# First attention block: constants through TensorE ahead of the tokens, key parts in front of the first scores, the second queries and the first tile's split behind the maxima

**Trace summary.** One profiled execution on the slowest core, in us unless ns is written; L12 is line 12 of the kernel. 1 busy time (PEld: TensorE's weight loads), 2 busy tenths in 40 slices (PEclk: granted clock), 3 DMA queues, 4 the chain that ended last, 5 costly groups with the idle time before them and its releaser, 6 DMA issues. The chain is left out here.

```text
span 513.8 us, 14149 instructions; the slowest of 8 cores (509.2 to 513.8 us)
## 1 busy us (share of the span) xinstructions
PE 471.2 (92%) x5046; PEld 349.6 (68%) x5046; DVE 433.4 (84%) x913; ACT 433.7 (84%) x883; POOL 262.3 (51%) x244
## 2 busy tenths in 40 slices
PE   1898999999799999999988799999999999999973
PEld 1553444454578878888766578788878888887763
DVE  7788999975689999988968789989999998999652
ACT  4646898888789989999969989899999999988763
POOL 4506000033586664776626787556766766656500
PEclk9999999999899999999999999999999999999997
DMA  8539600000233420432430336312434232333200
GB/s 226 158 65 270 212 1 2 1 1 2 63 83 104 126 75 11 124 102 69 165 84 2 90 87 203 83 44 83 125 82 140 74 84 57 116 84 83 57 27 11
DMA packets 22996, 44.65 MB, mean 87 GB/s; under 512 B 4944, under 2 KB 7264, under 8 KB 22640
## 3 DMA queue, kind: packets, MB, share of 16 engines
q1 hardware_dynamic: 21728, 41.90, 28.8%
q0 software_dynamic: 480, 1.40, 0.8%
q10 hardware_dynamic: 720, 0.46, 0.4%
HBM read 19.23 MB, written 0.13 MB: 38 GB/s over the span
## 5 line engine op out<-in xcount | busy, mean ns | idle before, releaser
L1109 POOL TENSOR_TENSOR rotn<-rot,rnorm 128x512 f32<-128x512 f32 x82 | 84.9, 1046 | 44.8 <-ACT rnorm L1341 41.1
L1105 POOL TENSOR_TENSOR rot<-rot 128x512 f32<-128x512 f32 x40 | 51.1, 1278 | 62.8 <-DVE rot L1159 62.6
L772 ACT ACTIVATE prob<-ps_e 128x512 f32<-128x512 f32 x128 | 69.3, 597 | 6.2 <-PE ps_e L872 4.4
L696 DVE TENSOR_REDUCE part<-banks 128x2 f32<-128x1024 f32 x54 | 63.4, 1219 | 3.9 <-PE banks L822 3.0
L1361 ACT ACTIVATE kT<-turns,halves 128x512 f32<-128x512 f32 x84 | 53.5, 696 | 9.6 <-PE turns L1420 8.5
L1431 PE MATMUL banks<-w_hi,x_hi 128*128 128x512 f32 x120 | 56.7, 473 | 4.8 <-issue 4.3
L1159 DVE TENSOR_TENSOR rot<-banks,tab 128x256 f32<-128x256 f32 x156 | 57.9, 412 | 0.0
L1156 DVE TENSOR_TENSOR rot<-banks,tab 128x512 f32<-128x512 f32 x78 | 53.2, 682 | 4.3 <-POOL tab L1092 2.2
L1420 PE MATMUL turns<-ident,rotn 128*128 128x128 f32 x328 | 47.2, 276 | 6.2 <-POOL rotn L1109 3.8
L1098 POOL TENSOR_TENSOR rot<-rot 128x512 f32<-128x512 f32 x38 | 48.0, 1282 | 4.4 <-DVE rot L1159 4.4
L1431 PE MATMUL banks<-w_hi,x_lo 128*128 128x512 f32 x120 | 47.9, 399 | 0.0
(11 more groups left out here) (187 smaller groups left out, 1131.8 us busy)
## 6 DMA issues: line engine op xcount, KB each, us to landing
big<-big SPq DMA_DIRECT2D x120, 128.0 KB, 2.4
w_raw<-in_lqkv SPq DMA_DIRECT2D x18, 512.0 KB, 4.1
big<-big SPq DMA_DIRECT2D x80, 64.0 KB, 2.0
wo_sb<-in_lwo SPq DMA_DIRECT2D x6, 512.0 KB, 6.0
w_sb<-in_lw SPq DMA_DIRECT2D x6, 384.0 KB, 6.3
ks<-w_hi SPq DMA_DIRECT2D x6, 256.0 KB, 5.3
w_sb<-in_lw SPq DMA_DIRECT2D x6, 192.0 KB, 6.1
xin<-in_x_all SPq DMA_DIRECT2D x4, 256.0 KB, 5.1
```

Source lines behind the costliest of these rows:

```text
L696: dve.tensor_reduce(part[:, n % 2, i // CHUNK, :, i % CHUNK:i % CHUNK + 1], ps_s[:, u % SRING], AX.X, ALU.max).then_inc(v_max, 1)
L772: act.activation(prob[:, u % PSLOTS], ps_e[:, ESLOT["exp", u] % ERING], ACT.Exp, scale=GD ** -0.5).then_inc(a_exp, 1)
L1105: pool.tensor_tensor(rot[:, 1, HEADS[h]], rot[:, 1, HEADS[h]], rot2[:, 1, HEADS[h]], ALU.add).then_inc(g_addk[h], 1)
L1109: pool.tensor_tensor(rotn[:, part, HEADS[h]], rot[:, part, HEADS[h]], rnorm[:, part, HEADS[h]].unsqueeze(2).broadcast_to([P, PAIRS, HD]), ...
```

**Timings so far.**

| | kernel before |
|---|---|
| time, median of 3 runs | 517.41 us |
| profiled execution | 516.62 us, span 513.8 us (cores 509.2 to 513.8 us) |
| busy share of the span | PE 92%, VectorE 84%, ScalarE 84%, GpSimd 51% |
| granted TensorE clock, mean of a core | 0.986 to 0.996 |
| tokens turned, chunk 0 / chunk 3 (4 transposes) | 1.09 us at 10.86 / 0.60 us at 19.66 |
| first chunk's XT saved / its high keys written | 13.26 us / 16.34 us |
| XT of chunk 3 saved / its projection | 20.35 us / 21.71 us |
| first tile split (two instructions) | 0.22 us at 31.89, 0.29 us at 32.14 |
| negated maxima of duos 0, 1, 2, 3 begin | 34.81, 46.16, 57.25, 67.72 us |
| rows of the first maxima saved | 37.08 us |

**Reference program.**

```python
def _L0_attn_ref(x, Wv, Wk, Wq, Wo, bo):
    values, keys, queries = (x @ Wv), (x @ Wk), (x @ Wq)      # each to (n, s, 16, 8)
    energy = jnp.einsum('nqhd,nkhd->nqkh', queries, keys)
    attention = jax.nn.softmax(energy / np.sqrt(d), axis=2)
    out = jnp.einsum('nqkh,nkhd->nqhd', attention, values)
    return out.reshape(n, s, e) @ Wo + bo
...
xn = _layernorm(x, axis=-1)
s = _L0_attn_ref(xn, ...)                # every core: all 2048 keys, 256 queries of its own
g = _silu(_L0_ffn_ref(xn, ...))          # six layers
x = x + s * g
```

**Modification.** Twenty-four multiplications of the identity with itself are put on TensorE, 16 in front of the first turn and 8 behind it, into the bank that later holds the first values. ScalarE takes the high keys of a chunk ahead of saving the turned tokens of the next. VectorE makes the low keys of all four chunks before its first reduction, TensorE projects chunk 3 and computes the values of chunk 0 before the first scores, and the other values each stand one score unit earlier. The last values use bank 0 in place of bank 2. VectorE's second query rows move from behind the second reduction to behind the negated maxima, and only one unit of the next duo (of two) is reduced in the first block. The split of the first tile moves to the second block, behind the maxima of duo 3. Fillers behind units 4 and 5 go; the fourth unit of duo 1 goes back to its place in the general order, with three fillers in place of two. The load of `rope_sb` moves to the end of GpSimd's program in the first block, and the last third of the low weights waits for the maxima of duo 1.

```diff
--- before.py
+++ after.py
@@ -45,7 +45,7 @@
 CHUNK = TILES * P // BANK
 UNITS = OWNT * CHUNK
 SRING = 2
-NEXT_SCORED, NEXT_REDUCED = 3, 2
+NEXT_SCORED, NEXT_REDUCED = 3, 1
 ERING = 3
 PSLOTS = 8
 TURN = 7
@@ -53,7 +53,9 @@
 FINISHED = (slice(0, 4), slice(4, 6), slice(6, 8))
 FIRST_HEADS = {1: (0, 0), 2: (0, 1), 3: (1, 0), 4: (1, 1)}
 FIRST_SQUARES = {7: (0, 0), 9: (0, 1), 11: (1, 0), 13: (1, 1)}
-IDLE_EACH, IDLE_LAST, IDLE_SEAM, IDLE_FIRST = 2, 3, 3, 2
+IDLE_EACH, IDLE_LAST, IDLE_SEAM, IDLE_FIRST = 2, 3, 3, 3
+WARM = (16, 8)
+SPLIT_AFTER = 3
 LOW_PIECE = 256
 XN_ACT = 2
 VCOL = GD + 1
@@ -236,7 +238,7 @@
         psq = ps[:, 1:3, :].rearrange("p b (g q) -> p (b g) q", q=OWN)
         ps_s = first["banks"]
         keybank = (ps_s[:, 0, 0, :], ps_s[:, 1, 0, :], ps[:, 0, :], ps[:, 3, :])
-        VBANK = (1, 0, 3, 2)
+        VBANK = (1, 0, 3, 0)
 
         x_in = [sem(f"x_in{j}") for j in range(CHUNKS)]
         w_in, eye_in, cst_in = (sem(n) for n in ("wA_in", "eye_in", "cst_in"))
@@ -284,7 +286,8 @@
             pool.memset(vs[:, :, :, GD:VCOL], 1.0).then_inc(g_const, 1)
             pool.wait_ge(x_in[CHUNKS - 1], 16)
             for name, src in sources.items():
-                pool.dma_start(params[name][:], src).then_inc(par, 16)
+                if name != "rope_sb":
+                    pool.dma_start(params[name][:], src).then_inc(par, 16)
             pool.wait_ge(g_const, 5)
             pool.wait_ge(xs_in, 32)
             pool.wait_ge(cst_in, 64)
@@ -294,6 +297,7 @@
             pool.wait_ge(a_khi, 2)
             for g in range(1, HGROUPS):
                 ones(g)
+            pool.dma_start(params["rope_sb"][:], sources["rope_sb"]).then_inc(par, 16)
             pool.wait_ge(g_const, 4 * HGROUPS + 2)
 
         @block.vector
@@ -364,15 +368,6 @@
                 dve.wait_ge(a_khi, c + 1)
                 dve.tensor_tensor(ksplit[1][:, cols], keybank[c], ksplit[0][:, cols].bitcast(F32),
                                   ALU.subtract).then_inc(v_klo, 1)
-
-            def split_first_x():
-
-                columns = slice(WORK[0][1] * P, (WORK[0][1] + 1) * P)
-                dve.wait_ge(xs_in, 32)
-                dve.tensor_copy(first["x_hi"][:], XS[:, columns]).then_inc(first["v_xhi"], 1)
-                dve.wait_ge(first["v_xhi"], 1)
-                dve.tensor_tensor(first["x_lo"][:], XS[:, columns], first["x_hi"][:].bitcast(F32),
-                                  ALU.subtract).then_inc(first["v_xlo"], 1)
 
             def reduce(u):
                 c, t = u // OWNT, u % OWNT
@@ -395,18 +390,13 @@
                 if i == 0:
                     from_identity()
             query_rows(0)
-            low_keys(1)
-            reduce(0)
-            low_keys(2)
-            low_keys(3)
-            for u in range(1, UNITS):
+            for c in range(1, CHUNKS):
+                low_keys(c)
+            for u in range(UNITS):
                 reduce(u)
-                if u == 1:
-                    query_rows(1)
-                if u == 5:
-                    split_first_x()
             dve.wait_ge(first["v_const"], 1)
             negated_maxima(dve, 0, part, nmax, mcols, maxima)
+            query_rows(1)
             for c in range(NEXT_REDUCED):
                 reduce_next(c)
 
@@ -449,8 +439,8 @@
                 act.activation(qhigh[:, 2 * b:2 * b + 2], psq[:, 2 * b:2 * b + 2], ACT.Copy).then_inc(a_qhi, 1)
 
             for i in range(CHUNKS + 3):
-                for stage, j in ((deviation, i - 1), (square, i), (normalized, i - 1), (save_turned, i - 2),
-                                 (high_keys, i - 3)):
+                for stage, j in ((deviation, i - 1), (square, i), (normalized, i - 1), (high_keys, i - 3),
+                                 (save_turned, i - 2)):
                     if 0 <= j < CHUNKS:
                         stage(j)
                     if i == CHUNKS and stage is deviation:
@@ -524,7 +514,7 @@
                 last.then_inc(p_maxt, 1)
 
             def values(c):
-                pe.wait_ge(*((v_qlo, 1), (v_klo, 3), (v_klo, 4), (v_qlo, 2))[c])
+                pe.wait_ge(*((v_qlo, 1), (v_klo, 3), (v_klo, 4), (a_v, 2))[c])
                 for t in range(4 * c, 4 * c + 4):
                     last = pe.matmul(ps[:, VBANK[c], t % 4 * P:(t % 4 + 1) * P], XT[:, t * P:(t + 1) * P], w[:, 1, :],
                                      start=True, stop=True)
@@ -535,8 +525,15 @@
                 for _ in range(count):
                     pe.matmul(bank, ident_r[:], ksplit[0][:, 0:BANK], start=True, stop=True)
 
+            def warm(count):
+
+                for _ in range(count):
+                    pe.matmul(ps[:, VBANK[0], 0:P], ident[:], ident[:], start=True, stop=True)
+
             pe.wait_ge(eye_in, 16)
+            warm(WARM[0])
             turn(0)
+            warm(WARM[1])
             turn(1)
             pe.wait_ge(w_in, 64)
             project(0)
@@ -545,21 +542,22 @@
             project(1)
             turn(3)
             project(2)
-            scores(0)
             project(3)
             values(0)
+            scores(0)
             scores(1)
             queries(1)
+            scores(2)
             values(1)
-            scores(2)
+            scores(3)
             values(2)
-            scores(3)
+            scores(4)
             values(3)
             pe.wait_ge(a_v, 1)
             pe.wait_ge(a_khi, 1)
-            for u in range(4, UNITS + SRING):
+            for u in range(5, UNITS + SRING):
                 scores(u)
-                if u < UNITS + SRING - 1:
+                if 6 <= u < UNITS + SRING - 1:
                     keep_clock(ps[:, VBANK[0], :], IDLE_EACH)
             keep_clock(ps[:, VBANK[0], :], IDLE_LAST)
             turn_maxima()
@@ -665,6 +663,9 @@
             pool.dma_start(params["scales"][:].rearrange("p a l d -> p (a l d)"), lscales.broadcast_to([P, 4 * DEPTH * HD])).then_inc(par, 16)
             for share in range(SHARES):
                 pool.wait_ge(weights["w_split_hi"], share + 1)
+                if share == SHARES - 1:
+
+                    pool.wait_ge(v_mcols, 2)
                 for at_col in range(share * INNER, (share + 1) * INNER, LOW_PIECE):
                     cols = slice(at_col, at_col + LOW_PIECE)
                     last = pool.tensor_tensor(weights["w_lo"][:, 0, cols], weights["w_raw"][:, cols],
@@ -702,6 +703,16 @@
                 need(dve, v_mcols, n - 1)
                 need(dve, p_maxt, n - 1)
                 negated_maxima(dve, n, part, nmax, mcols, maxima)
+                if n == SPLIT_AFTER:
+                    split_first_x()
+
+            def split_first_x():
+
+                columns = slice(WORK[0][1] * P, (WORK[0][1] + 1) * P)
+                dve.tensor_copy(first["x_hi"][:], XS[:, columns]).then_inc(first["v_xhi"], 1)
+                dve.wait_ge(first["v_xhi"], 1)
+                dve.tensor_tensor(first["x_lo"][:], XS[:, columns], first["x_hi"][:].bitcast(F32),
+                                  ALU.subtract).then_inc(first["v_xlo"], 1)
 
             def first_heads(part, h, projected, squared, summed, rotated):
 
@@ -807,7 +818,6 @@
                 if (n, i) == (1, NEXT_SCORED - 1):
                     for k in range(2):
                         exp_scores(0, k)
-                    scores(1, NEXT_SCORED)
                     keep_clock(IDLE_FIRST)
                 if n == 0 or UNITS * n + i < UNITS + NEXT_SCORED or (n, i) in scored:
                     return
```

**Forecast.** VectorE was taken to bound the kernel from the first reduction to the end of duo 7's maxima. Its terms, 2.4 - 1.28 - 0.6 + 0.7 - 0.6 - 0.3, gave +0.3 us: 517.6 us, range 516.1 to 518.9 us.

**Outcome.** New time over old: 0.9953, so close to no change.

The changed kernel takes 514.73 us (median of 6 runs, 514.09 to 515.81) against 517.23 us before (6 runs, 516.72 to 518.12): a ratio of 0.9953, 95% interval 0.9939 to 0.9967. That is 2.5 us faster, where 517.6 us and no change had been forecast.

The account below looks back on a forecast made before the run.

Parts of the forecast that it names:

- What bounds the stretch: First reduction to the end of duo 7's maxima: VectorE bounds the kernel, 54 second-block reductions taking 63.4 us, 3.9 us idle.
- The start: First block: first reduction at about 24.2 us, 2.4 us later, behind the last projection and first values; 1.28 us low keys done.
- the first maxima 0.5 us sooner: First block, duo 1: maxima negated about 0.5 us sooner than 34.81 us; query rows and tile's split only moved behind them.
- VectorE's idle time at the barrier: End of first block: grows from 1.12 to about 1.85 us, as one 1.2 us reduction moves across the barrier.
- the sum: VectorE's chain, whole change: 2.4 - 1.28 - 0.6 + 0.7 - 0.6 - 0.3 = +0.3 us.
- 0.6 us of idle time between the first reduction and the first maxima: First block, VectorE: 0.53 us idle before the second queries and about 0.1 us net of gaps before reductions go.
- the price of the held-up operations: Duo 1's small maxima operations: delayed low weights spare about 0.6 us, one having taken 0.65 us in place of 0.17 us.
- The strongest way to faster, named ahead: Start: warm TensorE and early high keys bring first reduction to 23 us, gapless reductions, 516.0 us; 0.27 for over 0.2% faster.

**Why the prediction was wrong.**

**The main cause: a wait that keeps GpSimd's last four subtractions away from VectorE's small operations on the maxima.** The four subtractions make the last third of the low weights; the small operations negate, cast and split the row maxima of the second pair of heads (duo 1). With that wait alone in the kernel before, the time fell to 515.05 us (ratio 0.9949, 0.9930 to 0.9969), and with it taken out of the changed kernel the time was 516.39 us (ratio 0.9993, 0.9964 to 1.0021). The whole change gave 514.73 us, ratio 0.9953. So the wait alone gives all of the gain. The rest of the change together is worth nothing that these runs can resolve, but without the wait the median was still 1.4 us below the 517.80 us of the kernel before, so a part of that size isn't excluded.

**What bounds the stretch: too simple.** The forecast said that VectorE's reductions bound it up to the last maxima. From duo 2 on the maxima follow every 10.47 us on all cores of both profiles. But in a stretch of 10.40 us, about one such step, TensorE's records left no gap, VectorE was busy for 9.79 us, and the split of the first tile (0.22 and 0.29 us on VectorE), now behind the maxima of duo 3, left that step at 10.47 us. So VectorE had about 0.5 us to spare in that step, and its work alone didn't set the pace.

**The start: near on the profiled core, in part by luck.** The forecast had the first reduction at 24.2 us, it began at 23.98 us. It had the first maxima 0.5 us sooner, they came 0.36 us sooner. It had VectorE's idle time at the barrier at 1.85 us, it was 1.84 us. That core had its maxima of duo 2 at 57.28 us against 57.25 us, where the sum said +0.3 us. Two errors in the sum nearly cancel. It took off 0.6 us of idle time between the first reduction and the first maxima, but VectorE's idle time there went only from 1.22 to 1.10 us. And it had no term for the split, whose 0.51 us left this way and cost nothing where it went.

**The step that failed: the price of the held-up operations.** The prediction put it at 0.6 us, from one operation of 0.65 us in place of 0.17 us on the core that the page showed. It then took that core's sum for the kernel's. That the hold-up existed and the wait would lift it was right, and on six of eight cores 0.6 us was near too: the step from duo 1's maxima to duo 2's fell from 11.09 us to 10.65 us with the wait alone and to 10.47 us with the whole change. For the kernel the term was mis-sized: the wait measured 2.75 us (517.80 to 515.05 us), as the time is that of the slowest of eight cores and this hold-up differs from core to core.

In the profile of before the cast next to that operation took 0.3 us on six cores, but 1.70 us on core 4 and 2.36 us on core 5. On both it ended within 0.05 us of the end of GpSimd's unbroken run of instructions. On core 5 TensorE stood idle for 1.92 us meanwhile, its granted clock then went from 1.00 to 0.50, and the step from duo 1's maxima to duo 2's took 13.80 us in place of the 11.09 us of most cores: 2.7 us more, of which about 1.6 us is the cast itself and the rest the slower scores behind it. In 21 of 26 runs of the kernel before some core's span was above 514.5 us; with the wait alone it was so in 0 of 10, and in the 6 runs of the whole change in none. Of the 33 cores above 514.5 us, 25 had a mean granted clock below 0.984, and none of the 80 cores with the wait alone had. The median of the runs' slowest spans was 515.7 us before and 512.85 us with the wait alone; the mean over all cores moved by 1.1 us only (512.25 to 511.18 us). So most of the gain is the slowest core coming back to the others.

How the slow cores came about is argued and not shown. The profiled execution of the kernel before had no core above 514.5 us, and in it core 2, with a cast of 0.31 us, had the same span as core 5, 513.8 us. A slow core also came about without a long cast: with the wait, the moves behind the maxima and the old start, one profiled core took 514.8 us. That the wait takes the slow cores away is measured; that they had a long cast and the fall of the clock behind it is an inference from core 5 and from the recorded clocks.

The Trainium skill, SBUF — State Buffer, section "Who interferes with whom", says that on VectorE casts in a two-port mode and operations with two SBUF inputs contend with GpSimd for a shared port pair (the latter with GpSimd's reads), "Whoever issues first gets the shared pair for the whole instruction", and that a `tensor_reduce` on this chip never contends. The traces agree on who is hit: casts (up to 2.36 us) and the two-input operation behind them (0.65 us) were held, while the reductions next to the long casts took 1.2 us as ever. No run shows the mode of this cast. The hold-up was longer than one instruction of the other engine: on core 5 the cast was held from 45.12 to 47.48 us, across several of GpSimd's subtractions of 0.69 us each and the 0.71 us table product, until GpSimd had nothing more. For the length, the measured 2.36 us decides.

**The strongest way to faster, named ahead: wrong in its reason.** It had a warm TensorE bring the first reduction to 23 us, and 516.0 us. On the profiled core that reduction began at 23.98 us, and the warm-up (the 24 multiplications of the identity) gives only about what the new order takes. Without it the changed kernel took 516.90 us (ratio 0.9994), with the first reduction 1.6 us later (25.0 against 23.4 us, medians of the cores). Added to the old order with the wait it gave 515.30 us against 515.05 us for the wait alone. The moves of the second queries and the split behind the maxima were worth as little: with the old order at the start, the wait and those moves took 515.22 us.

**What to carry to other kernels.**

When the time is that of the slowest of several cores, price a hold-up on every core of the profile, not on the one that the page shows: here it read 0.6 us on core 2 and 3.3 us above the usual step on core 5. A tiny VectorE operation on the critical chain should not lie beside a long unbroken run of GpSimd instructions; one wait that moves the tail of that run behind it took this kernel from 517.80 to 515.05 us. And fillers that keep TensorE's clock belong to the order they were placed for: when the order changes, look at the granted clock again.

**What was not expected of the hardware.**

- Beside the same run of GpSimd subtractions a cast of 128 x 4 elements took 0.30 to 0.32 us on six cores, 1.70 us on one and 2.36 us on another, and 0.17 us where the subtractions waited; the long ones lasted until the end of that run. Why some cores got in between two instructions and others did not is open.
- A pause of 1.92 us on TensorE was followed by a granted clock of 0.50 on core 5, while one of 1.27 us on core 4 in the same execution was not: its matmuls kept their durations (0.50 us for a pair of 512 columns).
- Two pairs of fillers (matmuls put in only to keep TensorE busy) of 0.73 us each decided 7.25 us (522.47 against 515.22 us): without them, on core 0, an idle time of 1.1 us stood in front of the granted clock's fall, and it stayed at 0.5 beyond the barrier.
